# A gather from a table in HBM: more rows fetched one by one, by byte offset, and a wait ahead of every group

## The chip, the cores and the metric

One NeuronCore of a Trainium2 chip runs the whole program. The time is that of the device, in microseconds (us), as a median of several executions; a profile shows one further execution. Engines: TensorE (PE, with its weight loads as PEld), VectorE (DVE), ScalarE (ACT), GpSimd (POOL) and SyncE (SP). SP, ACT and POOL issue DMAs.

## What is computed

A graph layer: 3125 nodes with 160 numbers each (64 scalars, 32 vectors of 3), 53,125 edges.

```python
h = jnp.maximum(_layernorm(x, axis=-1), 0.0)
s, v = h[:, :64], h[:, 64:].reshape(n, 32, 3)
xs, xv = s @ W1_s / 8, einsum("nmc,mk->nkc", v, W1_v) / sqrt(32)
w = silu(edge_embed @ fc_w1 + fc_b1) @ fc_w2 + fc_b2        # 192 weights an edge
xs_e, xv_e = xs[src], xv[src]                               # the gather
msg = products of w, xs_e, xv_e and the edge's 4 numbers
agg = segment_sum(msg, dst)                                 # the scatter
out = agg @ W2 + h @ Wsc, scalars and gates through silu
return x + h + out
```

`dst` is sorted, so the edges of a window of nodes lie together.

## The kernel before, in words

First a stage over nodes makes `table` in HBM: 3125 rows of 160 floats (640 bytes), the products xs and xv of every node. Then the edges are worked through in 416 tiles of 128 edges, 4 tiles to a group q (104 groups), 4 groups u = 0 to 3 to a round i (26 rounds, q = 4i + u). For each group TensorE makes the hidden layer and, from it, the weights; VectorE multiplies weights and gathered rows (`products`, L713 to L726); TensorE scatters the products into a window of 12 nodes, and VectorE adds the window to `agg`. Three rounds behind (LEAD), each round also finishes one tile of 125 nodes: ScalarE copies its columns, TensorE multiplies, ScalarE makes gates (`node_tile`, L596), VectorE adds the input, SP stores it (`store`, L525).

The gathered rows of a tile come in one of three ways:

- POOL issues one indirect DMA for a tile (L576), from the row numbers in `src_sb`. The buffer `gath` has four places, one for each u. Every second group POOL waits for the products that free two places, and for weights (L568 to L570).
- In rounds 1 to 24 the last tile of u = 3 is made from `x` gathered ahead of the loop (`raw`), not from the table.
- The "slow" tiles (`slow`, buffer of its own for each) are fetched row by row, long ahead, one DMA of 640 bytes a row. SP fetches NS = 6 tiles, ROWS = 32 rows in each of rounds 1 to 24 (`fetch`, L529; row numbers go from `slow_i` into registers by `indices`, L532); ScalarE fetches NA = 3 tiles, 18 rows in each of rounds 1 to 22 (`fetch_rows`, L650). SP's tile m is used at round i = SLOW_FROM + m, u = 1: ScalarE waits for it and copies it into `gath` at step u = 0 of that round (L611 to L615), in front of the semaphore that tells TensorE of the hidden layer. ScalarE's tiles are used at u = 2 (L616 to L620). One more short tile, the last of all, has LAST = 5 rows, fetched by SP in round 24.

Each engine works its queue in the order written. SP's in a round: embeddings for u = 0 and 1 (waits for a hidden layer to free the buffer), registers loaded with row numbers, half of the rows, embeddings for u = 2 and 3, the other half, the store of the tile finished in the round before. The store waits for VectorE's residual (`n_res`), and ScalarE's gates of the next tile wait for the store to land (`n_out`, L600). On ScalarE a step is: hidden layer, copies of slow or raw rows, a copy that seeds the weights with their bias (L639, waits for products two groups back), the node tile's part, its row fetches.

Of the kernel before, what the change touches and what calls it, by code (L numbers as in the profile page):

```python
# [11 lines left out]
N = 3125  # L12
E = 53125
D = 160
# [3 lines left out]
TE = 128  # L18
QT = 4
NQ = -(-E // (TE * QT))  # L20
NT = NQ * QT
EP = NT * TE
SLOTS = 4
NI = NQ // SLOTS
# [7 lines left out]
LEAD = 3  # L32
# [11 lines left out]
assert NR % RG == 0  # L44


NS, ROWS = 6, 32
SLOW_FROM = NI - NS
NA, ACT_ROWS = 3, 18
ACT_FROM = NI - NA  # L50
LAST = E - (NT - 1) * TE
FETCHED = [((SLOW_FROM + m) * SLOTS + 1) * QT + QT - 1 for m in range(NS)] + [
# [2 lines left out]
assert NI * SLOTS == NQ and NN * NTN == N and NG * G == NN and NI - LEAD == NN - 2  # L55


def build(nc, x, src_raw, src_t, src_q, dst_t, dst_q, sh_t, emb_t, w1s, w1v, fc1, fb1, fc2, fb2, w2s, w2v, wscs, wscv, out):
    ctx = ExitStack()
    with ctx:  # L60
        def sb(name, shape, dt=F32):
# [2 lines left out]
        def sem(name):  # L64
            return ctx.enter_context(nc.semaphore(name))
# [50 lines left out]
        raw_rstd = sb("raw_rstd", [128, NR])  # L116
        table = nc.dram_tensor("table", [N, D], F32, kind="Internal").ap()

        agg_v = agg[:, 0:N * AC].rearrange("p (n c) -> p n c", c=AC)
        xv = x.rearrange("(t p) d -> p t d", p=NTN)  # L120
        tablev = table.rearrange("(t p) d -> p t d", p=NTN)
# [28 lines left out]
        widest = sbt("widest", [1, 1])  # L150
        s_x = [sem(f"s_x{g}") for g in range(NG)]
        s_raw = [sem(f"s_raw{g}") for g in range(NR // RG)]
        s_slow, s_src, s_rstat, s_rmv, s_rstd2, s_rinv = (sem("s_" + n) for n in ("slow", "src", "rstat", "rmv", "rstd2", "rinv"))
        s_idx, s_dq, s_wn, s_wo, s_oz = (sem("s_" + n) for n in ("idx", "dq", "wn", "wo", "oz"))
        s_pz, s_ident, s_iota, s_zero, s_cact, s_clear = (
# [35 lines left out]
        def node_sp(sp):  # L191
            sp.dma_start(raw_i[:, :], src_raw).then_inc(s_rawi, 16)
            for g in range(NG):
                for lo, hi in ((0, WIDE), (WIDE, NTN)):
                    sp.dma_start(x_sb[lo:hi, g * G:g * G + G, :], xv[lo:hi, g * G:g * G + G, :]).then_inc(s_x[g], 16)
            sp.dma_start(src_sb[:, :], src_t).then_inc(s_src, 16)
            sp.dma_start(dq[:, :, :], dst_q).then_inc(s_dq, 16)
            sp.dma_start(dst_sb[:, :], dst_t).then_inc(s_idx, 16)
            for m, t in enumerate(FETCHED):
                sp.dma_start(slow_i[:, m * TE:m * TE + TE], src_q[t:t + 1, :]).then_inc(s_slow, 16)  # L200
            sp.dma_start(sh_sb[:, :, :], sh_t).then_inc(s_idx, 16)

            sp.wait_ge(s_oz, 1)
            for dst, w in other_loads:
                sp.dma_start(dst, w).then_inc(s_wo, 16)
            for t0, t1, pairs in stores:
                sp.wait_ge(s_sb, pairs)
                for lo, hi in ((0, WIDE), (WIDE, NTN)):
                    sp.dma_start(tablev[lo:hi, t0:t1, :], prod[lo:hi, t0:t1, :]).then_inc(s_tabw, 16)
            sp.wait_ge(s_spread, 1)  # L210
# [75 lines left out]
        def node_dve(dve):  # L286
# [107 lines left out]
            windows()  # L394
            passes_needed()
            output_weights()
            for g in range(1, HEAD_RAW):
                raw_moments(g)
            nc.vector.memset(agg[:, 0:DVE_CLEAR], 0.0).then_inc(s_clear, 1)
# [114 lines left out]
        def passes():  # L514
            with nc.Block() as block:
                @block.sync
                def _(sp):
                    def embeddings(i, u):
                        q = i * SLOTS + u
                        if i > 0:  # L520
                            sp.wait_ge(p_hidps, q - SLOTS + 2)
                        sp.dma_start(emb[0:2 * NB, u:u + 2, :], emb_t[:, q * 2 * TE:(q + 2) * 2 * TE].rearrange(
                            "p (u e) -> p u e", u=2)).then_inc(p_emb[u // 2], 16)

                    def store(t):  # L525
                        sp.wait_ge(n_res, t + 1)
                        sp.dma_start(out[bass.ds(t * NTN, NTN), :], res[of(t)][:, :]).then_inc(n_out, 16)

                    def fetch(m, p, r):  # L529
                        sp.dma_start(slow[p:p + 1, m, :], table[bass.ds(r, 1), :]).then_inc(p_slow[m], 16)  # L530

                    def indices(n0, n1):  # L532
                        return nc.values_load_multi_w_load_instructions(
                            slow_i[0:1, n0:n1], engines=[mybir.EngineType.SP], min_val=0, max_val=N - 1,
                            skip_runtime_bounds_check_because="src lies in [0, N)")[1]

                    for i in range(NI):
                        n0 = ROWS * (i - 1)
                        n1 = min(n0 + ROWS, NS * TE)
                        for u in range(SLOTS):  # L540
                            if u % 2 == 0:
                                embeddings(i, u)
                            if i == 1 and u == 0:
                                sp.wait_ge(s_slow, 16 * len(FETCHED))
                                sp.wait_ge(s_tabw, TABLE_IN)
                            if 0 <= n0 < n1:
                                if u == 0:
                                    idx = indices(n0, n1)
                                for n in range(n0 + ROWS * u // SLOTS, min(n0 + ROWS * (u + 1) // SLOTS, n1)):
                                    fetch(n // TE, n % TE, idx[n - n0])  # L550
                            if i == NI - 2 and u == 0:
                                m = NS + NA
                                for p, r in enumerate(indices(m * TE, m * TE + LAST)):
                                    fetch(m, p, r)
                            if i > LEAD and u == SLOTS - 1:
                                store(i - LEAD - 1)
                    store(NN - 3)
                    store(NN - 2)
                    sp.wait_ge(n_res, NN)
                    sp.dma_start(out[N - NTN:N - NTN + WIDE, :], res[2][0:WIDE, :]).then_inc(n_out, 16)  # L560
                    sp.wait_ge(n_out, 16 * NN + 16)

                @block.gpsimd
                def _(pool):
                    pool.wait_ge(s_tabw, TABLE_IN)
                    for q in range(NQ):
                        u = q % SLOTS
                        if q >= SLOTS and q % 2 == 0:  # L568
                            pool.wait_ge(p_prod, q - SLOTS + 2)
                            pool.wait_ge(p_w, q - 1)  # L570
                        raw_tile = u == SLOTS - 1 and q // SLOTS >= RAW_FROM
                        slow_tile = u == 1 and q // SLOTS >= SLOW_FROM or u == 2 and q // SLOTS >= ACT_FROM
                        for j in range(QT - raw_tile - slow_tile):
                            t = q * QT + j
                            arrived = p_gath[u] if q < NQ - 1 else p_last[j]
                            nc.gpsimd.indirect_dma_start(  # L576
                                gath[:, u, j, :], None, table,
                                bass.IndirectOffsetOnAxis(ap=src_sb[:, t:t + 1], axis=0)).then_inc(arrived, 16)
                    for u in range(SLOTS):
                        pool.wait_ge(p_gath[u], landed(NI - 1 - u // (SLOTS - 1), u))  # L580
                    for j in range(QT - 1):
                        pool.wait_ge(p_last[j], 16)

                @block.scalar
                def _(act):
# [64 lines left out]
                    def fetch_rows(i, u):  # L650
# [4 lines left out]
                            return  # L655
                        if u == 0:
                            if i == 1:
                                act.wait_ge(s_slow, 16 * len(FETCHED))
                                act.wait_ge(s_tabw, TABLE_IN)
                            rows[:] = nc.values_load_multi_w_load_instructions(  # L660
                                slow_i[0:1, NS * TE + n0:NS * TE + n1], engines=[mybir.EngineType.Activation], min_val=0,
                                max_val=N - 1, skip_runtime_bounds_check_because="src lies in [0, N)")[1]
                        for n in range(n0 + ACT_ROWS * u // SLOTS, min(n0 + ACT_ROWS * (u + 1) // SLOTS, n1)):
                            m, p = NS + n // TE, n % TE
                            act.dma_start(slow[p:p + 1, m, :], table[bass.ds(rows[n - n0], 1), :]).then_inc(p_slow[m], 16)

                    def raw_std(g):
                        act.wait_ge(p_rmv, g - HEAD_RAW + 1)
# [20 lines left out]
                def _(dve):  # L689
# [176 lines left out]
                    for i in range(LEAD + 1):  # L866
                        for u in range(SLOTS):
# [2 lines left out]
                                raw_moments(HEAD_RAW + u)  # L870
                            if i == 2 and u < NR // RG - HEAD_RAW:
                                raw_scale(HEAD_RAW + u)
                    with dve.Fori(LEAD + 1, SLOW_FROM) as i:
                        for u in range(SLOTS):
                            step(i, u, i - LEAD)
                    for i in range(SLOW_FROM, NI):
                        for u in range(SLOTS):
                            step(i, u, i - LEAD)
                    dve.wait_ge(p_agg, NT)
# [167 lines left out]
```

## Time and profile before

| | us |
|---|---|
| median of 3 runs | 528.97 (526.73 to 530.21) |
| the profiled execution, its own time | 531.44 |
| its span in the trace | 529.8 |
| PE / PEld / DVE busy | 470.2 / 350.5 / 353.3 |
| ACT / POOL busy | 209.6 / 387.6 |
| mean granted clock of TensorE | 0.95 |

The chain that ended last is POOL 32%, PE 27%, issue 18%, DMA 11%, DVE 5%, SP's queue 3%. Busy times count an engine's own instructions; register instructions and the issue of DMAs from SP and ACT are not in them, so these two queues are read from the timeline. A granted clock of 1.0 is TensorE's 2.4 GHz, 0.5 is 1.2 GHz.

### The profile page before, as it was taken

Reading aid. Unit: us, or ns where it says so; the run is one execution under the profiler, and the core shown is the slowest. Engines: PE = TensorE matmul, PEld = TensorE weight load, DVE = VectorE, ACT = ScalarE, POOL = GpSimd, SP = SyncE. Lnnn points to the kernel's source line nnn. Section 1 sums busy time; section 2 is a strip of 40 time slices with the busy share of each in tenths; the row PEclk is TensorE's granted clock in tenths of the full one; section 3 lists DMA queues with packets and bytes.
Section 4 is the critical chain, followed back from the end, with each engine's and each line's share of the span. In section 5 each row is a group of like instructions: output and inputs, shape, how many; then the busy total and the mean of one; then the engine's idle time right before and its main releaser. Section 6 shows DMA issues by size and latency. Waiting matters only on the chain.

```text
span 529.8 us, 18827 instructions
## 1 busy us (share of the span) xinstructions
PE 470.2 (89%) x5423; PEld 350.5 (66%) x5423; DVE 353.3 (67%) x1235; ACT 209.6 (40%) x422; POOL 387.6 (73%) x419
## 2 busy tenths in 40 slices
PE   6977887998999989899899799888899899999986
PEld 6944555666777766677566577556667576767665
DVE  6987756657377566666666656676666667677763
ACT  4782244334235333333434334244343254343521
POOL 7777777777757777777777777777777777777760
PEclk9989999898599999889999999999899899999995
DMA  9942222222222222222222232322223232222320
GB/s 203 290 130 75 71 75 73 72 79 69 81 60 73 76 79 75 73 76 78 72 76 78 66 82 72 82 69 77 78 70 82 72 82 68 81 76 71 83 68 20
DMA packets 35171, 44.15 MB, mean 83 GB/s; under 512 B 10003, under 2 KB 27553, under 8 KB 35113
## 3 DMA queue, kind: packets, MB, share of 16 engines
q0 software_dynamic: 19488, 33.29, 23.5%
q1 hardware_dynamic: 14447, 9.97, 7.2%
q10 hardware_dynamic: 1178, 0.32, 0.3%
q14 instruction: 45, 0.37, 0.2%
q8 instruction: 13, 0.21, 0.2%
HBM read 39.54 MB, written 4.00 MB: 82 GB/s over the span
## 4 chain that ended last, share of the span: by engine, by line
POOL 32%; PE 27%; issue 18%; DMA 11%; DVE 5%; SPq 3%; DVEq 1%; ACT 1%; ACTq 1%; POOLq 0%
POOL gath L576 28%; DMA gath<-table,src_sb 10%; PE ps L908 9%; PE ps L918 5%; POOL raw L228 4%; PE ps L895 4%; PE ps L913 3%; DVE P L722 3%; SPq L530 2%; PE ps L914 1%; PE ps L901 1%; PE ps L948 1%; PE ps L900 1%; DVEq L745 1%; DVE P L717 1%
## 5 line engine op out<-in xcount | busy, mean ns | idle before, releaser
L576 POOL DMA_INDIRECT gath<-table,src_sb x382 | 362.7, 949 | 119.1 <-issue 108.9
L918 PE MATMUL ps<-S,P 128*64 128x24 f32 x2496 | 169.5, 220 | 0.0
L908 PE MATMUL ps<-fc_sb,hid 128*128 128x384 f32 x416 | 161.7, 514 | 0.4
L918 PEld LDWEIGHTS ps<-S,P 128*64 128x64 f32 x2496 | 158.3, 141 | 0.0
L913 PE MATMUL ps<-S,P 128*64 128x36 f32 x832 | 118.8, 237 | 41.4 <-DVE P L722 31.2
L913 PEld LDWEIGHTS ps<-S,P 128*64 128x64 f32 x832 | 82.0, 139 | 104.0 <-issue 60.6
L717 DVE TENSOR_TENSOR P<-ps,gath 128x512 f32<-128x512 f32 x103 | 71.2, 691 | 116.8 <-DMA gath<-table,src_sb 107.5
L639 ACT COPY ps<-fb_sb 128x768 f32<-128x768 f32 x104 | 83.8, 806 | 106.1 <-DVE P L722 105.9
L914 PE MATMUL ps<-S,P 128*64 128x12 f32 x832 | 108.6, 208 | 0.0
L762 DVE TENSOR_TENSOR agg<-ps,agg 128x48 f32 x412 | 84.4, 205 | 34.5 <-ACT res L602 5.4
L722 DVE TENSOR_TENSOR P<-ps,gath 128x384 f32<-128x384 f32 x206 | 104.3, 548 | 0.0
L609 ACT ACTIVATE hid<-ps,fb_sb 128x256 f32<-128x256 f32 x104 | 49.3, 474 | 137.8 <-issue 74.8
L908 PEld LDWEIGHTS ps<-fc_sb,hid 128*128 128x128 f32 x416 | 78.6, 200 | 35.6 <-issue 6.9
L914 PEld LDWEIGHTS ps<-S,P 128*64 128x64 f32 x832 | 84.0, 142 | 0.0
L895 PE MATMUL ps<-emb,fc_sb 128*128 128x256 f32 x208 | 74.5, 441 | 8.8 <-DMA emb<-emb_t 4.5
L895 PEld LDWEIGHTS ps<-emb,fc_sb 128*128 128x128 f32 x208 | 32.5, 195 | 14.0 <-DMA emb<-emb_t 5.1
L708 DVE TENSOR_TENSOR S<-M,sh_sb 128x192 f32<-128x192 f32 x104 | 37.4, 359 | 0.9
L591 ACT COPY aggT<-agg 128x500 f32<-128x500 f32 x24 | 26.3, 1094 | 18.9 <-DVE agg L762 18.9
L228 POOL DMA_INDIRECT raw<-x,raw_i x24 | 23.2, 968 | 7.2 <-issue 7.2
L702 DVE TENSOR_TENSOR M<-iota,dstrel 128x48 f32<-128x48 f32 x104 | 21.2, 204 | 7.5 <-issue 5.5
L601 ACT ACTIVATE gates<-ps 125x32 f32<-125x32 f32 x25 | 4.9, 197 | 41.6 <-PE ps L948 35.6
L948 PE MATMUL ps<-wo_v,aggT 96*125 96x32 f32 x144 | 19.6, 274 | 0.0
(122 smaller groups left out, 356.3 us busy)
## 6 DMA issues: line engine op xcount, KB each, us to landing
slow<-table SPq DMA_DIRECT2D x773, 0.6 KB
slow<-table ACTq DMA_DIRECT2D x384, 0.6 KB
gath<-table,src_sb POOLq DMA_INDIRECT x382, 2.5
out<-res SPq DMA_DIRECT2D x24, 78.1 KB
x_sb<-x SPq DMA_DIRECT2D x5, 350.0 KB
emb<-emb_t SPq DMA_DIRECT2D x52, 32.0 KB
table<-prod SPq DMA_DIRECT2D x3, 420.0 KB
sh_sb<-sh_t SPq DMA_DIRECT2D x1, 840.0 KB
```

Source lines behind the costliest of these rows:

```text
L228: nc.gpsimd.indirect_dma_start(raw[:, r, :], None, x, bass.IndirectOffsetOnAxis(ap=raw_i[:, r:r + 1], axis=0)).then_inc(s_raw[r // RG], 16)
L576: nc.gpsimd.indirect_dma_start(gath[:, u, j, :], None, table, bass.IndirectOffsetOnAxis(ap=src_sb[:, t:t + 1], axis=0)).then_inc(arrived, 16)
L609: ins = nc.scalar.activation(hid[:, u % 2, :, :].rearrange("p g e -> p (g e)"), hid_ps(u), ACT.Silu, bias=fb1_sb[:, 0:1])
L639: nc.scalar.copy(w_ps(u)[:, :, 0:WN], fb2_sb[:, :].unsqueeze(1).broadcast_to([128, QT, WN])).then_inc(p_seed, 1)
L717: nc.vector.tensor_tensor(pu[:, :, 0:128].rearrange("p j (a m) -> p j a m", a=2), w[:, :, 0:128].rearrange("p j (a m) -> p j a m", a=2), g ...
L722: ins = nc.vector.tensor_tensor(pu[:, :, 128:PC].rearrange("p j (c a m) -> p j c a m", c=NC, a=2)[:, :, :, a, :], w[:, :, lo:lo + V0].unsq ...
L762: nc.vector.tensor_tensor(a, out_ps(u)[:, j, :, :].rearrange("p n c -> p (n c)"), a, ALU.add).then_inc(p_agg, 1)
L895: ins = nc.tensor.matmul(hid_ps(u), fc1_sb[:, :], emb[:, u, :], start=True, stop=True)
L908: ins = nc.tensor.matmul(w_ps(u)[:, 2 * g:2 * g + 2, 0:WN], hid[:, u % 2, g, :], fc2_sb[:, :, :], start=False, stop=True, skip_group_check ...
L913: nc.tensor.matmul(oj[0:64, :, 0:3], pj[:, 64:128], sj[:, :, 1:4], start=True, stop=True)
L914: nc.tensor.matmul(oj[0:64, :, 3], pj[:, 0:64], sj[:, :, 0], start=True, stop=True)
L918: ins = nc.tensor.matmul(oj[64:128, :, c:4:3 - c], pj[:, lo:lo + 64], sj[:, :, 0:2 + c:1 + c], start=(c == 0), stop=(c == NC - 1), skip_gr ...
```

## The change

SP fetches seven tiles in place of six, 36 rows a round in place of 32, through round 25, and loads its row numbers in two halves of 18, one at u = 0 and one at u = 2. ScalarE fetches six tiles in place of three, 32 rows a round in place of 18, through round 24. So four tiles leave POOL: 378 gathers in place of 382. The rounds with slow tiles begin at i = 19 (SP's, u = 1) and i = 20 (ScalarE's, u = 2), before at 20 and 23.

Row numbers are multiplied by 640 once, by VectorE ahead of the loop, and a fetch uses the result as a byte offset into the table seen as bytes. The row numbers arrive by one DMA in place of ten (`src_one`).

POOL waits in front of each group, for the products that free its one place, and for the weights of two groups ago.

```diff
-NS, ROWS = 6, 32
+NS, ROWS = 7, 36
-NA, ACT_ROWS = 3, 18
+NA, ACT_ROWS = 6, 32
+ROW_BYTES = 4 * D
+HALF = ROWS // 2
...
+        table_bytes = table.rearrange("n d -> (n d)").bitcast(mybir.dt.uint8)
+        def slow_row(m, p):
+            return slow[p:p + 1, m, :].bitcast(mybir.dt.uint8)
...
-            for m, t in enumerate(FETCHED):
-                sp.dma_start(slow_i[:, m * TE:m * TE + TE], src_q[t:t + 1, :]).then_inc(s_slow, 16)
+            sp.dma_start(slow_i[:, :], src_one).then_inc(s_slow, 16)
...
+            dve.wait_ge(s_slow, 16)
+            nc.vector.tensor_scalar_mul(slow_i[:, :], slow_i[:, :], float(ROW_BYTES)).then_inc(s_offset, 1)
...
-                        sp.dma_start(slow[p:p + 1, m, :], table[bass.ds(r, 1), :]).then_inc(p_slow[m], 16)
+                        sp.dma_start(slow_row(m, p), table_bytes[bass.ds(r, ROW_BYTES)].unsqueeze(0)).then_inc(p_slow[m], 16)
...
-                        n0 = ROWS * (i - 1)
-                        n1 = min(n0 + ROWS, NS * TE)
                         for u in range(SLOTS):
+                            n0 = ROWS * (i - 1) + HALF * (u // 2)
+                            n1 = min(n0 + HALF, NS * TE)
...
-                                sp.wait_ge(s_slow, 16 * len(FETCHED))
+                                sp.wait_ge(s_offset, 1)
...
-                                if u == 0:
+                                if u % 2 == 0:
                                     idx = indices(n0, n1)
-                                for n in range(n0 + ROWS * u // SLOTS, min(n0 + ROWS * (u + 1) // SLOTS, n1)):
+                                for n in range(n0 + HALF * (u % 2) // 2, min(n0 + HALF * (u % 2 + 1) // 2, n1)):
                                     fetch(n // TE, n % TE, idx[n - n0])
...
-                        if q >= SLOTS and q % 2 == 0:
-                            pool.wait_ge(p_prod, q - SLOTS + 2)
+                        if q >= SLOTS:
+                            pool.wait_ge(p_prod, q - SLOTS + 1)
                             pool.wait_ge(p_w, q - 1)
...
-                            act.dma_start(slow[p:p + 1, m, :], table[bass.ds(rows[n - n0], 1), :]).then_inc(p_slow[m], 16)
+                            act.dma_start(slow_row(m, p), table_bytes[bass.ds(rows[n - n0], ROW_BYTES)].unsqueeze(0)).then_inc(p_slow[m], 16)
```

## Rows read from the trace of the kernel before

**Rows 1.** Costliest groups: line engine op out<-in xcount | busy, mean ns | idle before, releaser

```profile
L576 POOL DMA_INDIRECT gath<-table,src_sb x382 | 362.7, 949 | 119.1 <-issue 108.9
...
L717 DVE TENSOR_TENSOR P<-ps,gath 128x512 f32<-128x512 f32 x103 | 71.2, 691 | 116.8 <-DMA gath<-table,src_sb 107.5
...
L639 ACT COPY ps<-fb_sb 128x768 f32<-128x768 f32 x104 | 83.8, 806 | 106.1 <-DVE P L722 105.9
```

**Rows 2.** Timeline of POOL, two stretches: start, length, what [idle before <-releaser]

```profile
143.67 0.94 POOL L576 DMA_INDIRECT gath<-table,src_sb  x1 [0.30 <-issue]
...
150.04 0.94 POOL L576 DMA_INDIRECT gath<-table,src_sb  x1 [2.92 <-PE ps L908]
...
315.83 0.95 POOL L576 DMA_INDIRECT gath<-table,src_sb  x1 [0.31 <-issue]
317.08 0.95 POOL L576 DMA_INDIRECT gath<-table,src_sb  x1 [0.30 <-issue]
```

**Rows 3.** Timeline of SP's queue, one round: DMAs alone, without register instructions

```profile
303.90 0.28 SPq L527 DMA_DIRECT2D out<-res  x1
...
314.49 6.38 SPq L530 DMA_DIRECT2D slow<-table  x16
322.72 0.28 SPq L527 DMA_DIRECT2D out<-res  x1
```

**Rows 4.** Timeline of SP's queue and of ScalarE, end of the run

```profile
489.31 0.28 SPq L527 DMA_DIRECT2D out<-res  x1
...
492.04 0.20 ACT L601 ACTIVATE gates<-ps 125x32 f32<-125x32 f32 x1 [5.79 <-DMA out<-res]
...
496.64 0.31 ACT L615 COPY gath<-slow 128x160 f32<-128x160 f32 x1
498.76 0.80 ACT L639 COPY ps<-fb_sb 128x768 f32<-128x768 f32 x1 [1.81 <-DVE P L722]
...
505.69 0.20 ACT L601 ACTIVATE gates<-ps 125x32 f32<-125x32 f32 x1 [2.92 <-PE ps L948]
...
510.44 0.80 ACT L639 COPY ps<-fb_sb 128x768 f32<-128x768 f32 x1 [2.41 <-DVE P L722]
```

**Rows 5.** Timeline of TensorE: the weights' matmuls of groups 21 and 57

```profile
142.53 2.77 PE L908 MATMUL ps<-fc_sb,hid 128*128 128x384 f32 x4
...
309.64 1.45 PE L908 MATMUL ps<-fc_sb,hid 128*128 128x384 f32 x4
```

**Rows 6.** One line's instructions, SP's fetches (L530): ns min/median/max, first and last start

```profile
L530 SPq FUSED_REGOPS  x773: 37/37/51, 39.0 to 488.9; - x194
L530 SPq MOVE slow<-table x773: 29/29/38, 39.1 to 489.0; - x194
L530 SPq DMA_DIRECT2D slow<-table x773: 224/228/298, 39.2 to 489.0; - x194
```

**Rows 7.** The same of register loads: SP's (L533), ScalarE's (L660), some alone

```profile
L533 SPq TENSOR_LOAD <-slow_i x25: 805/2392/2492, 37.1 to 475.8; - x25
...
L533 SPq TENSOR_LOAD <-slow_i x1: 2063/2063/2063, 53.4 to 53.4; - x1
...
L533 SPq TENSOR_LOAD <-slow_i x2: 805/1579/2353, 470.1 to 475.8; - x2
...
L660 ACTq TENSOR_LOAD <-slow_i x1: 4494/4494/4494, 301.7 to 301.7; - x1
...
L660 ACTq TENSOR_LOAD <-slow_i x1: 1640/1640/1640, 320.4 to 320.4; - x1
...
L660 ACTq TENSOR_LOAD <-slow_i x1: 1521/1521/1521, 449.2 to 449.2; - x1
```

**Rows 8.** Timeline of SP's queue and VectorE, ahead of the loop and at its start

```profile
8.43 3.01 SPq L200 DMA_DIRECT2D slow_i<-src_q  x10
...
35.77 4.33 DVE L399 MEMSET agg<- 128x5120 f32 x1 [1.02 <-issue]
...
50.90 0.69 DVE L717 TENSOR_TENSOR P<-ps,gath 128x512 f32<-128x512 f32 x1 [2.35 <-DMA gath<-table,src_sb]
```

More of the change, by code:

```diff
@@ L55, with build @@
 assert NI * SLOTS == NQ and NN * NTN == N and NG * G == NN and NI - LEAD == NN - 2
-def build(nc, x, src_raw, src_t, src_q, dst_t, dst_q, sh_t, emb_t, w1s, w1v, fc1, fb1, fc2, fb2, w2s, w2v, wscs, wscv, out):
+def build(nc, x, src_raw, src_t, src_one, dst_t, dst_q, sh_t, emb_t, w1s, w1v, fc1, fb1, fc2, fb2, w2s, w2v, wscs, wscv, out):
     ctx = ExitStack()
@@ L152, in build @@
         s_raw = [sem(f"s_raw{g}") for g in range(NR // RG)]
+        s_offset = sem("s_offset")
         s_slow, s_src, s_rstat, s_rmv, s_rstd2, s_rinv = (sem("s_" + n) for n in ("slow", "src", "rstat", "rmv", "rstd2", "rinv"))
@@ L529, in fetch @@
                     def fetch(m, p, r):
-                        sp.dma_start(slow[p:p + 1, m, :], table[bass.ds(r, 1), :]).then_inc(p_slow[m], 16)
+                        sp.dma_start(slow_row(m, p), table_bytes[bass.ds(r, ROW_BYTES)].unsqueeze(0)).then_inc(p_slow[m], 16)
                     def indices(n0, n1):
                         return nc.values_load_multi_w_load_instructions(
-                            slow_i[0:1, n0:n1], engines=[mybir.EngineType.SP], min_val=0, max_val=N - 1,
+                            slow_i[0:1, n0:n1], engines=[mybir.EngineType.SP], min_val=0, max_val=(N - 1) * ROW_BYTES,
                             skip_runtime_bounds_check_because="src lies in [0, N)")[1]
                     for i in range(NI):
-                        n0 = ROWS * (i - 1)
-                        n1 = min(n0 + ROWS, NS * TE)
                         for u in range(SLOTS):
+                            n0 = ROWS * (i - 1) + HALF * (u // 2)
+                            n1 = min(n0 + HALF, NS * TE)
                             if u % 2 == 0:
@@ L657, in fetch_rows @@
                             if i == 1:
-                                act.wait_ge(s_slow, 16 * len(FETCHED))
+                                act.wait_ge(s_offset, 1)
                                 act.wait_ge(s_tabw, TABLE_IN)
@@ L661, in fetch_rows @@
                                 slow_i[0:1, NS * TE + n0:NS * TE + n1], engines=[mybir.EngineType.Activation], min_val=0,
-                                max_val=N - 1, skip_runtime_bounds_check_because="src lies in [0, N)")[1]
+                                max_val=(N - 1) * ROW_BYTES, skip_runtime_bounds_check_because="src lies in [0, N)")[1]
                         for n in range(n0 + ACT_ROWS * u // SLOTS, min(n0 + ACT_ROWS * (u + 1) // SLOTS, n1)):
                             m, p = NS + n // TE, n % TE
-                            act.dma_start(slow[p:p + 1, m, :], table[bass.ds(rows[n - n0], 1), :]).then_inc(p_slow[m], 16)
+                            act.dma_start(slow_row(m, p), table_bytes[bass.ds(rows[n - n0], ROW_BYTES)].unsqueeze(0)).then_inc(p_slow[m], 16)
                     def raw_std(g):
@@ L872, in _ @@
                                 raw_scale(HEAD_RAW + u)
-                    with dve.Fori(LEAD + 1, SLOW_FROM) as i:
+                    with dve.Fori(LEAD + 1, min(SLOW_FROM, ACT_FROM)) as i:
                         for u in range(SLOTS):
                             step(i, u, i - LEAD)
-                    for i in range(SLOW_FROM, NI):
+                    for i in range(min(SLOW_FROM, ACT_FROM), NI):
                         for u in range(SLOTS):
@@ L1028 @@
         "src_t": src.reshape(NT, TE).T,
-        "src_q": src.reshape(NT, TE),
+        "src_one": src.reshape(NT, TE)[FETCHED].reshape(1, len(FETCHED) * TE),
         "dst_t": dst.reshape(NT, TE).T,
```

## The prediction, made before any run of the change

> **What bounds the kernel now.** I read the page's shares and chain first, then POOL's instructions in order of time, then SP's and ScalarE's queues, because the change adds work to those two. POOL issues 382 gathers and is idle before them almost only for "issue"; VectorE's products wait 107.5 us for those gathers [rows 1]. In the middle of the run one gather starts 1.25 us after the one before (315.83, 317.08, and so through the run) [rows 2], so a round of 15 gathers (i = 1 to 19) takes 18.75 us, one of 14 (i = 20 to 22) 17.5 us and one of 13 (i = 23 to 25) 16.25 us. POOL really stood still once: 2.92 us before 150.04, for weights that TensorE made late [rows 2]. So POOL's count times 1.25 us sets the pace, and moving gathers off it is worth 1.25 us each, as long as nobody else needs a longer round.
>
> The one who comes next is SP's queue. Between one store and the next it does one round: store, embeddings, a load of 32 row numbers into registers, 16 fetches, embeddings, 16 fetches. In [rows 3] the store goes at 303.90 and the last fetch ends at 314.49 + 6.38 = 320.87: 16.97 us of work in a round of 18.8 us. The 1.85 us to the store at 322.72 is all the slack SP has, and it shrinks in the shorter rounds. At i = 24 it has the last tile's five rows to fetch besides and is late: the store goes at 489.31, and ScalarE's gates wait 5.79 us for it to land [rows 4], because `res` has one buffer for tiles 0 to 22.
>
> **The change, part by part.**
>
> *Gathers.* One tile more by SP and three more by ScalarE take four gathers from POOL: 4 x 1.25 = 5.0 us less, if POOL stays the bound.
>
> *POOL's wait in front of each group.* Behind it are only gathers. An even group now waits for one group of products fewer than before, an odd one for weights it did not ask for. The weights of two groups ago are normally done long before: those of group 57 start at 309.64 and take 1.45, so end at 311.09, and POOL starts group 59 at 315.83, 4.7 us later [rows 2, 5]. One place has it the other way: where TensorE is late, POOL starts group 23 at 143.67 while the weights of group 21 end at 142.53 + 2.77 = 145.30. The new wait would cost 1.6 us there, and the 2.92 us stop that follows at 150.04 takes it back [rows 2, 5]. I cost the wait at 0; without that cover it costs 1.6 us.
>
> *One fetch.* Now it is a register multiplication (37 ns), a move (29) and the DMA (228) on SP's queue [rows 6]. Sixteen of them in 6.38 us [rows 3] are (6.38 - 0.23) / 15 = 0.410 us apart, so some 39 ns lie around each of the three. Row number x 160 x 4 becomes a ready byte offset, so the multiplication should go: 0.410 - 0.037 - 0.039 = 0.334 us. Bounds: 0.410 if a multiplication stays, 0.266 if the move goes too. I take 0.334, as the move belongs to the DMA's own tile in the trace and not to the arithmetic.
>
> *Loading row numbers.* This is the part that decides. ScalarE's 22 loads of 18 numbers do not take one time: 4.49 us at 301.7, 1.64 at 320.4, and so on, alternating round by round between these two [rows 7]. What alternates is the address: load i starts at word 768 + 18(i-1), so in every second round it starts 8 bytes off a multiple of 16. SP's loads of 32 all start on such a multiple and take 2.39 us (median). If a load on a multiple takes four words at a time and one off it takes word after word, the counts are 6 accesses (18 words), 8 (32 words), 18 (18 words, off), and 1.64 / 6, 2.39 / 8, 4.49 / 18 are 0.27, 0.30 and 0.25 us each. ScalarE's last load, six words off a multiple, takes 1.52: 0.25 us each again [rows 7]. After the change SP loads 18 words twice a round, at words 36(i-1) and 36(i-1) + 18. The second is always 8 bytes off. So SP pays 1.64 + 4.49 = 6.13 us where it paid 2.38. Bounds: 2 x 1.64 = 3.3 if SP doesn't care, 2 x 4.49 = 9.0 if both are slow. ScalarE's loads of 32 start on multiples and should take about 2.4 us each time.
>
> The Trainium skill (Runtime: NRT & Kernel Launch, Instruction fetch mechanics) says that a register load costs about 200 ns for each register, in bulk too. By it SP's 36 would take 7.2 us in place of 6.13, 1.07 us more in each of 24 rounds, and an estimate of the time would be some 577 us. The trace's 32 numbers in 2.39 us are 75 ns each, so it agrees only with the loads off a multiple (0.25 us each).
>
> *SP's round.* 16.97 - 2.38 + 6.13 + 36 x 0.334 - 32 x 0.410 = 16.97 - 2.38 + 6.13 - 1.10 = 19.6 us. That is more than POOL's 18.75, and 3.4 more than the 16.25 that POOL would need from i = 20 on. With the bounds of the fetch it is 17.2 or 22.4; with cheap loads 16.8.
>
> *What is late then.* SP's store is late, the gates behind it, the next hidden layer on ScalarE's queue, then TensorE's weights. POOL's slack of 4.7 us hides it for some rounds; then the kernel runs at SP's pace. First loads come at 37.1 now and after, as the table sets them [rows 7]. Early rounds run some 0.6 us shorter (loads 2.06 in place of 2.39 [rows 7]): 4 x 19.0 = 76, which is 113. From there i = 5 to 24 are 20 x 19.6 = 392, plus 2.5 for the five rows at i = 24 (0.81 of load [rows 7] and 5 x 0.334): 507.5. Then SP's seventh tile, whose last 32 rows it fetches in the last round: embeddings twice 0.4, load 1.64, 18 x 0.334, load of 14 off a multiple 14 x 0.25 = 3.5, 14 x 0.334, some 0.5 between: 17, so 525 with the landing. Today ScalarE copies the last such tile into the gather buffer at 496.64, 33.2 us before the end. ScalarE's later waits of 1.81, 2.92 and 2.41 us [rows 4] would be used up, so the end comes 26 to 33 us after that copy; I take 27: 552, against a span of 529.8: 22 us more.
>
> *ScalarE.* At SP's prices 32 fetches at 0.334 in place of 18 at 0.410 add 10.7 - 7.4 = 3.3 us a round, and the load saves (1.64 + 4.49) / 2 - 2.4 = 0.7. ScalarE's seed copies wait 105.9 us for products [rows 1], 4 us a round, which hides it; I cost it at 0. Without that cover it is 2.6 us in a round, still hidden behind SP's.
>
> *VectorE.* One multiplication over 1 x 1792 numbers; a fill of 128 x 5120 takes 4.33 us, so about 1.5 us. Groups 2 and on wait 2.35 us for their gather at 50.90, and SP is not ready before 37.1 [rows 7, 8]: hidden; 1.5 us if that wait were gone. SP issues one DMA of row numbers in place of ten (3.01 us [rows 8]), in a stretch where the table's products come later anyway: 0.
>
> **Rivals.**
>
> *SP's load doesn't care for the address.* Then SP's round is 16.8 us and POOL keeps the pace: 5.0 us less. SP is still late in the last round: store(20) about 3 us late, then 15 us for the last rows, so the copy at 496.64 - 5 waits for some 499, 7 us, of which ScalarE's waits above take all but 1 or 2. 529.8 - 5.0 + 1.6 is 526.4. For it: no load of SP is off a multiple now, so nothing shows SP's price. Against it: two sizes and two offsets on ScalarE give one price per access, and SP's 8 accesses cost what ScalarE's 6 do. It decides from two loads under 5.3 us together (SP's round under 18.75) on. This is the other side.
>
> *The fetch loses its move too.* SP's round is 17.3: hidden up to i = 19, then 1 us late in each of four rounds, plus 2.5: some 6 us at the last store, and the last rows come by 503. With 27 us behind them 530, no change.
>
> *The multiplication stays, or both loads are slow.* SP's round is 22.4, 2.8 us more in 24 rounds: 552 + 67 = 619. For it: ScalarE's slow loads show that 0.25 us a register can be paid; against it, no load that starts on a multiple of 16 bytes pays it [rows 7]. The skill's rule above leans this way.
>
> **How the numbers follow.** A profiled execution of 531.44 us stands 2.5 above the median 528.97 of three runs, so I add the difference to the median: 528.97 + 22 = 551. Chances: forecast 0.52; address without effect 0.22 (525.6 with the difference added to the median; 0.09 of it faster by over 1%, if the last round costs nothing and the tail gains a little); move gone too 0.16; 619 0.10. A measurement of this kernel can tell about 1% from no change. Faster by over 1% 0.09, within 1% 0.29 (0.13 and 0.16), slower 0.62. Range: the forecast's own is 540 (SP's round 19.0) to 565 (20.2); with the cases near no change it is 523 to 566, which leaves out 0.10 above and some of the 0.09 below.
>
> **What would show it.** SP's register loads: about 1.6 and 4.5 us in turn; fetches 0.33 us apart with no register multiplication before the move. SP's waits for the residual gone, gates waiting for the store in most rounds, POOL waiting for TensorE's weights in the last third, its gathers no longer 1.25 us apart there. ScalarE waiting for the last slow tile at i = 25. If SP's loads are both near 1.6 us, the forecast is wrong at that step; if SP still waits for the residual in most rounds, it is wrong that SP becomes the bound.

## The result: slower by 2.2%, and the profile after

The changed kernel takes 540.83 us (median of 10 runs, 538.46 to 545.05) against 529.60 (10 runs): a ratio of 1.0221, with a 95% interval of 1.0185 to 1.0256. The forecast was 551, slower, in a range of 523 to 566. The direction and the place, SP's queue, came out; the size is half of what was forecast (11 us, not 22). The profiled execution behind the rows has a span of 543.4 us and a time of its own of 545.35, 4.5 above the median. TensorE's granted clock is no rival for the loss: it is 0.915 to 0.952 over the ten runs, and 0.921 to 0.940 over the eleven of the kernel before that stand beside the first experiments.

First the page of the changed kernel: the chain that ended last, and the groups that answer to [rows 1] (L585 is POOL's gather, L726 VectorE's product, L648 ScalarE's seed copy, L610 its gates).

```profile
PE 28%; SPq 26%; issue 13%; POOL 13%; DMA 5%; DVE 3%; ACTq 1%; DVEq 1%; ACT 0%; POOLq 0%
...
L585 POOL DMA_INDIRECT gath<-table,src_sb x378 | 359.4, 951 | 136.9 <-issue 103.4
L726 DVE TENSOR_TENSOR P<-ps,gath 128x512 f32<-128x512 f32 x103 | 71.2, 691 | 112.2 <-DMA gath<-table,src_sb 88.0
L648 ACT COPY ps<-fb_sb 128x768 f32<-128x768 f32 x104 | 83.9, 807 | 39.4 <-DVE P L731 39.2
```

POOL issues four gathers fewer, yet is idle 136.9 us before them instead of 119.1: what grew is not "issue". SP's queue holds 26% of the chain. ScalarE's seed copies wait 39.2 us where they waited 105.9, so most of the wait that the prediction took as ScalarE's cover is gone from this place. The waits of the changed kernel say what each of the three queues waits for (engine, line, releaser: us in total, times, longest).

```profile
POOL gath L585 <- PE ps L917: 31.0, 33, 6.2
...
SPq L536 <- DVE res L800: 29.8, 4, 21.1
...
ACT gates L610 <- DMA out<-res: 12.7, 4, 6.1
ACT gath L624 <- DMA slow<-table: 6.8, 1, 6.8
```

SP waits for a residual at 4 stores now, two of them behind its last row, where it was 23 times and 73.2 us: at the other stores the residual is ready before SP comes. POOL waits 31.0 us for TensorE's weights, 23.9 of them after 400 us.

One round of SP's queue in the middle of the run answers to [rows 3] (L536 store, L531 embeddings, L539 fetches), and two register loads of this round to [rows 7] (ns min/median/max, first and last start).

```profile
302.18 0.28 SPq L536 DMA_DIRECT2D out<-res  x1
302.51 0.33 SPq L531 DMA_DIRECT2D emb<-emb_t  x1
304.73 5.75 SPq L539 DMA_DIRECT2D slow<-table  x18
310.64 0.33 SPq L531 DMA_DIRECT2D emb<-emb_t  x1
314.98 5.73 SPq L539 DMA_DIRECT2D slow<-table  x18
322.40 0.28 SPq L536 DMA_DIRECT2D out<-res  x1
```

```profile
L542 SPq TENSOR_LOAD <-slow_i x1: 1764/1764/1764, 302.9 to 302.9; - x1
...
L542 SPq TENSOR_LOAD <-slow_i x1: 3878/3878/3878, 311.0 to 311.0; - x1
```

The two loads of 18 numbers cost 1.76 and 3.88 us in turn. From round 5 to round 24 the first takes 1.71 to 2.00 us, 1.84 in the mean, and the second 3.86 to 3.89. The fetches are (5.73 - 0.23) / 17 = 0.324 us apart. The work of the round is 314.98 + 5.73 - 302.18 = 18.53 us where it was 16.97. That is 0.2 us under POOL's 18.75 (rounds 20 to 23, back to back, take 18.5 to 19.1), but far over the 16.25 that POOL needs in the last rounds. There the store falls back. The same queue at the end of the run, then ScalarE and POOL (start, length, what, [idle before <-releaser]):

```profile
473.00 0.28 SPq L536 DMA_DIRECT2D out<-res  x1
...
494.46 0.28 SPq L536 DMA_DIRECT2D out<-res  x1
...
497.09 5.76 SPq L539 DMA_DIRECT2D slow<-table  x18
502.90 0.33 SPq L531 DMA_DIRECT2D emb<-emb_t  x1
506.43 4.44 SPq L539 DMA_DIRECT2D slow<-table  x14
```

```profile
496.95 0.20 ACT L610 ACTIVATE gates<-ps 125x32 f32<-125x32 f32 x1 [6.11 <-DMA out<-res]
...
512.24 0.32 ACT L624 COPY gath<-slow 128x160 f32<-128x160 f32 x1 [6.79 <-DMA slow<-table]
```

```profile
427.09 0.95 POOL L585 DMA_INDIRECT gath<-table,src_sb  x1 [0.30 <-DVE P L731]
...
445.40 0.94 POOL L585 DMA_INDIRECT gath<-table,src_sb  x1 [2.20 <-PE ps L917]
...
464.27 0.94 POOL L585 DMA_INDIRECT gath<-table,src_sb  x1 [0.49 <-issue]
...
482.23 0.94 POOL L585 DMA_INDIRECT gath<-table,src_sb  x1 [1.93 <-PE ps L917]
...
504.85 0.94 POOL L585 DMA_INDIRECT gath<-table,src_sb  x1 [6.17 <-PE ps L917]
```

These are POOL's first gathers of rounds 21 to 25. Up to round 20 nothing is lost: round 19 begins at 393.15, where the kernel before begins it at 394.80, and round 20 takes 16.4 us. Rounds 21 to 24 then take 18.3, 18.9, 18.0 and 22.6 us in place of 16.25.

The store of round 24 goes at 494.46, where the kernel before had it at 489.31 [rows 4]. The gates wait 6.11 us for it, the hidden layer stands behind the gates, and TensorE's weights behind that: POOL stands still for 6.17 us. Then the seventh tile's last 32 rows, which stand behind that store, end at 510.87, and ScalarE copies the tile at 512.24 instead of 496.64 [rows 4]. From there to the end it is 31.2 us.

### The profile page after: what moved, and what is told of

Same layout as the page of the kernel before. It is cut to its first block, busy times and chain, and to the rows that moved or that the text cites. A ratio compares the mean times of both kernels' runs of the same rounds, so it can differ in the third digit from the quotient of the medians.

```text
span 543.4 us, 18730 instructions
## 1 busy us (share of the span) xinstructions
PE 485.4 (89%) x5423; PEld 356.5 (66%) x5423; DVE 355.2 (65%) x1236; ACT 208.6 (38%) x426; POOL 384.7 (71%) x415
## 4 chain that ended last, share of the span: by engine, by line
PE 28%; SPq 26%; issue 13%; POOL 13%; DMA 5%; DVE 3%; ACTq 1%; DVEq 1%; ACT 0%; POOLq 0%
SPq L539 16%; POOL gath L585 13%; PE ps L917 9%; SPq L542 9%; PE ps L927 5%; DMA gath<-table,src_sb 5%; PE ps L904 4%; PE ps L922 3%; DVE P L731 2%; PE ps L957 1%; PE ps L923 1%; SPq L531 1%; PE ps L910 1%; PE ps L950 1%; ACTq L674 1%
## 5 line engine op out<-in xcount | busy, mean ns | idle before, releaser
L585 POOL DMA_INDIRECT gath<-table,src_sb x378 | 359.4, 951 | 136.9 <-issue 103.4
L917 PE MATMUL ps<-fc_sb,hid 128*128 128x384 f32 x416 | 173.6, 545 | 0.0
L726 DVE TENSOR_TENSOR P<-ps,gath 128x512 f32<-128x512 f32 x103 | 71.2, 691 | 112.2 <-DMA gath<-table,src_sb 88.0
L771 DVE TENSOR_TENSOR agg<-ps,agg 128x48 f32 x412 | 84.4, 205 | 44.8 <-ACT res L611 16.4
L917 PEld LDWEIGHTS ps<-fc_sb,hid 128*128 128x128 f32 x416 | 82.8, 211 | 40.0 <-issue 11.5
L648 ACT COPY ps<-fb_sb 128x768 f32<-128x768 f32 x104 | 83.9, 807 | 39.4 <-DVE P L731 39.2
L904 PE MATMUL ps<-emb,fc_sb 128*128 128x256 f32 x208 | 76.8, 453 | 20.0 <-ACT gath L641 10.7
L610 ACT ACTIVATE gates<-ps 125x32 f32<-125x32 f32 x25 | 4.9, 196 | 42.8 <-PE ps L957 30.1
L957 PE MATMUL ps<-wo_v,aggT 96*125 96x32 f32 x144 | 19.5, 274 | 0.0
```

The source lines that it names most:

```text
L585: nc.gpsimd.indirect_dma_start(gath[:, u, j, :], None, table, bass.IndirectOffsetOnAxis(ap=src_sb[:, t:t + 1], axis=0)).then_inc(arrived, 16)
L648: nc.scalar.copy(w_ps(u)[:, :, 0:WN], fb2_sb[:, :].unsqueeze(1).broadcast_to([128, QT, WN])).then_inc(p_seed, 1)
L726: nc.vector.tensor_tensor(pu[:, :, 0:128].rearrange("p j (a m) -> p j a m", a=2), w[:, :, 0:128].rearrange("p j (a m) -> p j a m", a=2), g ...
L771: nc.vector.tensor_tensor(a, out_ps(u)[:, j, :, :].rearrange("p n c -> p (n c)"), a, ALU.add).then_inc(p_agg, 1)
L904: ins = nc.tensor.matmul(hid_ps(u), fc1_sb[:, :], emb[:, u, :], start=True, stop=True)
L917: ins = nc.tensor.matmul(w_ps(u)[:, 2 * g:2 * g + 2, 0:WN], hid[:, u % 2, g, :], fc2_sb[:, :, :], start=False, stop=True, skip_group_check ...
```

## The experiments

The theory: SP's queue is what became late, by the slow second load of each round and by the seventh tile's last rows in round 25. The rivals: ScalarE's queue with its 32 rows (rival 1), the last tile's arrival alone (rival 2), POOL's wait in front of every group (rival 3). Ratios are against the kernel before, on the same chip.

**Both loads of a round on a multiple of 16 bytes.**

```diff
-HALF = ROWS // 2
+FIRST = 20
...
-    n0 = ROWS * (i - 1) + HALF * (u // 2)
-    n1 = min(n0 + HALF, NS * TE)
+    n0 = ROWS * (i - 1) + FIRST * (u // 2)
+    part = FIRST if u < 2 else ROWS - FIRST
+    n1 = min(n0 + part, NS * TE)
...
```

> The changed kernel with SP's 36 rows of a round split 20 and 16 instead of 18 and 18, so that both register loads of a round start on a multiple of 16 bytes; 36 fetches, seven tiles and everything else stay. Theory (SP's queue is what became late; the second load of a round is 3.87 us where the first is 1.75 to 1.95): both loads take about 1.6 to 2.2 us, none 3.9, SP's round falls from 18.9 us to about 17, the last rounds lose less, and the time falls from 541 to about 527 to 533. Rival 1 (ScalarE's queue, with 8 fetches a step and a load of 32 rows, makes hid and with it the weights late): SP's loads shrink but the time stays at 538 to 542. Rival 2 (only the last tile's arrival and the last store chain cost): SP ends some 30 us earlier on its fetches, so the time falls too, by at most the 6.8 us that ScalarE's copy waits for the slow tile, to about 534.

Measured: 536.14 us, ratio 1.0046 (1.0002 to 1.0089). The loads of this kernel, its end on SP and ScalarE (L625 is the copy of SP's slow tile here), and POOL's first gathers of rounds 21 and 25:

```profile
L542 SPq TENSOR_LOAD <-slow_i x51: 799/1213/1789, 38.0 to 499.4; - x51
```

```profile
490.28 0.28 SPq L536 DMA_DIRECT2D out<-res  x1
...
500.45 3.81 SPq L539 DMA_DIRECT2D slow<-table  x12
```

```profile
506.46 0.32 ACT L625 COPY gath<-slow 128x160 f32<-128x160 f32 x1 [4.97 <-DMA slow<-table]
```

```profile
433.76 0.95 POOL L586 DMA_INDIRECT gath<-table,src_sb  x1 [0.56 <-issue]
...
500.05 0.97 POOL L586 DMA_INDIRECT gath<-table,src_sb  x1 [0.30 <-issue]
```

No load takes over 1.79 us, and 1.75 of the 2.21 points are gone with the same fetches, tiles and gathers. So the address of the loads cost some 9 us of the 11. Rival 1 falls. POOL's rounds 21 to 24 take 66.3 us in sum where the changed kernel's take 77.8 (427.09 to 504.85): 5.3 us of this gain lie in rounds 21 to 23, ahead of the last store and the last tile, so rival 2 isn't the whole of the loss. What remains is a wait of 4.97 us for the last slow tile: its rows stand behind the store of round 24, which goes at 490.28. The share that rival 2 had is real, and the time is above the 527 to 533 that the theory gave.

**POOL's wait as it was.**

```diff
-    if q >= SLOTS:
-        pool.wait_ge(p_prod, q - SLOTS + 1)
+    if q >= SLOTS and q % 2 == 0:
+        pool.wait_ge(p_prod, q - SLOTS + 2)
```

> The changed kernel with POOL's wait as it was, in front of every second group only. Theory (SP's queue): nothing changes, 541 within 1%. Rival 3 (the wait in front of every group keeps POOL idle: 31.0 us in 33 waits on the scatter now, 9.6 in 23 before): those waits shrink to about 10 us and the time falls to about 525 to 532.

Measured: 544.04 us, ratio 1.0234 (1.0193 to 1.0275). POOL's idle for the weights (L917, which the expectation calls the scatter) is 21.4 us in 15 waits instead of 31.0 in 33, and the time did not fall: POOL waits because the weights are late, not because it looks more often. Rival 3 falls.

**ScalarE's part undone.**

```diff
-NA, ACT_ROWS = 6, 32
+NA, ACT_ROWS = 3, 18
```

> The changed kernel with ScalarE's part undone: three tiles and 18 rows a round on ScalarE as before, so POOL gathers 381 tiles; SP's seven tiles and 36 rows, the byte offsets and POOL's wait in front of every group stay. Theory (SP's queue): SP's round stays at about 18.9 us and the time at 538 to 545, since three gathers of 1.25 us given back to POOL are hidden behind what is late on SP. Rival 1 (ScalarE's queue): the time falls back to 527 to 532.

Measured: 542.55 us, ratio 1.0210 (1.0168 to 1.0253). The loss stays when ScalarE's part is gone, so it isn't ScalarE's.

**SP's part undone.**

```diff
-NS, ROWS = 7, 36
+NS, ROWS = 6, 32
```

> The changed kernel with SP's part undone: six tiles and 32 rows a round on SP, in two loads of 16 rows that both start on a multiple of 16 bytes; ScalarE's six tiles and 32 rows, the byte offsets and POOL's wait in front of every group stay (POOL gathers 379 tiles). Theory (SP's queue): SP's round falls to about 15 us, below POOL's, POOL is the bound again with three gathers fewer than in the kernel before, and the time is 523 to 530. Rival 1 (ScalarE's queue): the time stays at 538 to 542. Rival 3 (POOL's wait): it stays at 536 or more.

Measured: 529.90 us, ratio 0.9944 (0.9921 to 0.9968). With SP back at six tiles, and its two loads of 16 on multiples, the rest of the change is a small gain.

**The kernel before, its list moved by 8 bytes.** The disputed price by itself.

```diff
-slow_i = sb("slow_i", [1, len(FETCHED) * TE], I32)
+slow_i = sb("slow_i", [1, len(FETCHED) * TE + 2], I32)
...
-    slow_i[0:1, n0:n1], engines=[mybir.EngineType.SP], ...
+    slow_i[0:1, 2 + n0:2 + n1], engines=[mybir.EngineType.SP], ...
```

> The kernel before with the list of row numbers moved by two words (8 bytes) in its buffer, and nothing else: each of SP's loads of 32 rows then starts 8 bytes behind a multiple of 16 instead of on one. ScalarE's loads of 18 rows, which alternated, swap places. Theory (the address makes a register load slow): SP's loads go from 2.39 us to 32 times the 0.215 us a word that the changed kernel showed, 6.9 us, SP's round from about 17 us to about 21.5 us, above POOL's 18.75, and the time from 529 to 570 to 590. Rival (the load's length or its place in the queue, not its address): loads stay at 2.4 us and the time at 529 within 1%.

Measured: 594.87 us, ratio 1.1207 (1.1159 to 1.1255). SP's loads (L533) and the chain of this kernel:

```profile
L533 SPq TENSOR_LOAD <-slow_i x25: 1327/6827/7085, 39.6 to 541.2; - x25
```

```profile
SPq 58%; PE 22%; issue 14%; DMA 3%; DVE 2%; ACT 0%; DVEq 0%
```

Two words of offset make a load of 32 numbers 6.83 us instead of 2.39, which is 0.213 us a number, the same price as 3.88 / 18 = 0.215. (ScalarE's slow and fast loads only swap rounds.) SP's queue holds 58% of the chain, and SP waits for a residual at 3 stores instead of 23. The time lies 5 us above the upper end of what was expected; the granted clock of the profile is 0.859, 0.950 before, and how much of the 64 us lies in that is not shown.

**The byte offsets alone, in the kernel before.** The core of the edit:

```diff
+    nc.vector.tensor_scalar_mul(slow_i[:, :], slow_i[:, :], float(ROW_BYTES)).then_inc(s_offset, 1)
...
-    sp.dma_start(slow[p:p + 1, m, :], table[bass.ds(r, 1), :])
+    sp.dma_start(slow_row(m, p), table_bytes[bass.ds(r, ROW_BYTES)].unsqueeze(0))
```

> The kernel before with the byte offsets alone: one multiplication on VectorE, no register multiplication in front of a fetch; six tiles and 32 rows a round on SP, three and 18 on ScalarE, POOL's wait in front of every second group. Theory (POOL sets the time of the kernel before, and SP has room): a fetch goes from 0.41 us to 0.32 us, SP's round falls by about 2.8 us, its waits for the residual grow by some 60 us in sum, and the time stays at 530 within 1%. Rival (SP's queue was part of the bound before): the time falls by 1% or more.

Measured: 529.58 us, ratio 0.9975 (0.9948 to 1.0002); SP's waits for the residual are 123.5 us instead of 73.2. A cheaper fetch buys SP room, and SP's room was not what set the time.

**Forty rows a round in two loads of 20.** The seventh tile is complete in round 23.

```diff
-NS, ROWS = 7, 36
+NS, ROWS = 7, 40
```

> The changed kernel with 40 rows a round on SP, in two loads of 20 that both start on a multiple of 16 bytes, so that the seventh tile is fetched by round 23 instead of round 25. Theory: the last tile's wait of 5 us that is left with 20 and 16 rows a round goes, but SP's round of about 17.5 us is longer than POOL's 16.4 us in rounds 20 to 22, so some 0 to 3 us come back there: 526 to 531. If the last tile's wait is not what is left, the time stays at 533 or more.

Measured: 528.55 us, ratio 0.9960 (0.9926 to 0.9994). From 1.0046 it falls by 0.9 points, 4.6 us, about the wait of 4.97 us that the kernel with 20 and 16 rows had. From POOL's first gather of round 25 to the end of the span it is 29.6 us here and some 34 there. So seven tiles and four more rows a round are no loss once the loads are cheap and the last rows come early.

**Forty rows, then 28.**

```diff
+PARTS = [(20, 20)] * 19 + [(16, 12)] * 5 + [(0, 0)]
...
-    n0 = ROWS * (i - 1) + HALF * (u // 2)
-    n1 = min(n0 + HALF, NS * TE)
+    part = PARTS[i - 1][u // 2] if i else 0
+    n0 = sum(a + b for a, b in PARTS[:max(i - 1, 0)]) + (PARTS[i - 1][0] if i and u > 1 else 0)
+    n1 = min(n0 + part, NS * TE)
...
```

> The changed kernel with SP's rows put where SP has room: 40 a round (20 and 20) up to round 19, 28 a round (16 and 12) in rounds 20 to 24, all loads on a multiple of 16 bytes, the seventh tile fetched by round 24. Theory: SP's round is about 17.5 us under POOL's 18.75, then about 13.5 us under POOL's 16.4, so SP is late nowhere, POOL sets the time with four gathers of 1.25 us fewer than before, and the time is 524 to 528, under that of the kernel before. If something else than SP's queue eats the gathers saved, it stays at 530 or more.

Measured: 529.12 us, ratio 0.9943 (0.9900 to 0.9986), above the 524 to 528 that the theory gave. It can't be told from the kernel with 40 rows in every round, so SP's longer round in rounds 20 to 22 costs nothing that is seen.

**Six tiles on SP, the slow loads left in.**

```diff
-NS, ROWS = 7, 36
+NS, ROWS = 6, 36
```

> The changed kernel with six tiles on SP instead of seven, and its 36 rows a round in two loads of 18, the second of them off a multiple of 16, as they are. SP's round stays at 18.9 us but its rows end in round 22 instead of round 25, so it is late in rounds 20 to 22 only; POOL gathers 379 tiles. Theory (the loss is SP's round of 18.9 us against POOL's 16.4 us in rounds 20 to 25, and the seventh tile's last rows): what is late by round 22, some 3 to 6 us, is hidden or won back in rounds 23 to 25, and the time is 527 to 533. Rival (the slow load costs in every round, through the store and the gates, not only at the end): 536 or more.

Measured: 528.58 us, ratio 0.9964 (0.9922 to 1.0006). The chain of this kernel, and SP's queue where its rows end:

```profile
SPq 52%; PE 16%; issue 14%; POOL 12%; DMA 3%; DVE 1%; ACTq 1%; ACT 0%; DVEq 0%; POOLq 0%
```

```profile
415.67 0.28 SPq L536 DMA_DIRECT2D out<-res  x1
...
434.60 0.28 SPq L536 DMA_DIRECT2D out<-res  x1
...
436.59 3.86 SPq L539 DMA_DIRECT2D slow<-table  x12
...
448.12 0.28 SPq L536 DMA_DIRECT2D out<-res  x1
```

SP's round is as long as in the changed kernel (18.93 us between the first two stores), the slow loads are all there, and SP's queue holds 52% of the chain. The loss is nil. A round of 18.9 us beside POOL's 18.75 costs nothing up to i = 19. From round 20 on POOL's rounds take 16.2 to 16.5 us: what SP is late in rounds 20 and 21 doesn't reach POOL, and after 440.45 SP has no rows left but the last tile's five. So the slow load alone isn't the loss, nor the seventh tile alone (0.9960 above): it is the two together, late on SP from round 19 on and seen on POOL in rounds 21 to 25.

**Forty rows once more, with two variants that differ by one thing each.**

> The kernel with 40 rows a round in two loads of 20 once more, beside the two kernels that differ from it by one thing, since they are told apart by less than one per cent. Theory: 0.991 to 0.998 of the kernel before, four gathers of 1.25 us in 530 being 0.991.

Measured: 527.92 us, ratio 0.9958 (0.9923 to 0.9992).

The first variant has POOL's wait as it was, by the diff of the second experiment.

> The kernel with 40 rows a round, with POOL's wait in front of every second group only. Here POOL sets the time, so a price of the wait would be seen. Theory (the wait costs nothing: it is 0.3 us in 32 places now against 0.3 us in 22 and one of 2.9 us before, and as many issue times are less): the same as with the wait in front of every group, within 0.4%. Rival (the wait costs up to 3 us): faster by 0.5%.

Measured: 529.06 us, ratio 0.9963 (0.9929 to 0.9997). No price of the wait is seen where POOL has the say either.

The second has three tiles on ScalarE, by the diff of the third.

> The kernel with 40 rows a round, with ScalarE's part undone: three tiles and 18 rows a round on ScalarE, so POOL gathers 381 tiles instead of 378. Theory (once SP is not late, POOL's gathers count again): slower than with six tiles on ScalarE by three gathers of 1.25 us, 3.75 us or 0.7%, that is about the time of the kernel before or 1 us under it. Rival (ScalarE's part brings nothing): the same as with six tiles.

Measured: 528.66 us, ratio 0.9962 (0.9931 to 0.9993). This missed the theory: three gathers more should have cost 3.75 us, 0.7%, and nothing is seen. POOL's timelines, the first gather of rounds 19 and 25, first with six tiles on ScalarE, then with three, then of the kernel before:

```profile
396.55 0.94 POOL L585 DMA_INDIRECT gath<-table,src_sb  x1 [0.43 <-issue]
...
495.55 0.95 POOL L585 DMA_INDIRECT gath<-table,src_sb  x1 [0.30 <-issue]
```

```profile
391.77 0.95 POOL L585 DMA_INDIRECT gath<-table,src_sb  x1 [0.30 <-DVE P L731]
...
494.45 0.95 POOL L585 DMA_INDIRECT gath<-table,src_sb  x1 [0.30 <-issue]
```

```profile
394.80 0.95 POOL L576 DMA_INDIRECT gath<-table,src_sb  x1 [0.30 <-issue]
...
498.78 0.95 POOL L576 DMA_INDIRECT gath<-table,src_sb  x1 [0.30 <-DVE P L722]
```

The stretch takes 99.0, 102.7 and 104.0 us: in it every gather saved is worth its 1.25 us (3.7 for three, 5.0 for four). But the first kernel came into it 4.8 us later than the second, out of rounds that have the same gathers in both. 2.8 of these lie in three rounds: 4, 13 and 18 take 20.0, 19.5 and 19.8 us in the first, at a granted clock of 0.65 to 0.66, and 18.8 to 18.9 in the second. The other profile of the same 40-row kernel has no such round and comes in at 394.19, still 2.4 us later than the second. So part of the gap is TensorE's clock; whether ScalarE's 32 rows make the rest is not settled. Rounds 1 to 18 take 338.2 to 341.4 us in the four profiles with 18 rows a round on ScalarE and 339.3 to 343.5 in the nine with 32 (the kernel with the moved list left out), which leans that way and overlaps.

## Why the prediction was right, and where it was wrong

**The loads of row numbers (mechanism right, size off).** The prediction read from ScalarE's loads in [rows 7] that a load which starts off a multiple of 16 bytes goes word by word, and that SP's second load would. Undoing the address alone took 9 of the 11 us away, and making it in the kernel before cost 64 us. On a multiple, 16 numbers take 1.17 us in the kernel with 20 and 16 rows and 20 take 1.39 in the one with 40, 0.29 and 0.28 for each four, and off it the price of a number is the same at 18 and at 32: the prediction's reading fits both, though no run shows the accesses themselves. The term was mis-sized: the pair was put at 1.64 + 4.49 = 6.13 us and measured 1.84 + 3.88 = 5.7 in the mean. SP pays 0.215 us a number where ScalarE's row gave 0.25. The rule of the Trainium skill that the prediction cited (Runtime: NRT & Kernel Launch, Instruction fetch mechanics: some 200 ns a register, in bulk too) stands close to these 0.215 us; on a multiple SP's 32 numbers take 2.39 us, 75 ns each, and there the measurement decides. The 577 us that the prediction worked out from the rule for the whole kernel were not seen.

**The fetch (right within 0.01 us).** Multiplication gone, move still there, 0.324 us apart where 0.334 was forecast.

**SP's round (the step that failed, by its size).** Forecast 19.6 us; the first loads of rounds 5 and 24 start at 114.0 and 473.7, so 19 rounds take 18.93 each, with what waits for the residual lie in them. The loads give 0.4 of the difference and the fetches 36 x 0.010 = 0.36; the rest is 0.1 the other way. The forecast's own range of 540 to 565 began at a round of 19.0, so the round lies outside it; that the time lies just inside, at 540.83, is the luck of a longer tail (below). These 0.7 us sit on an edge, for POOL's round is 18.75. At 19.6 SP falls behind from i = 5 on, which is what the prediction summed up; at 18.9 it keeps step up to i = 18 and falls behind only in the last rounds, from i = 19 on, where POOL has fewer gathers. The store of round 24, forecast for 507.5, went at 494.46: 13.0 us early, and 19 x 0.67 is 12.7. "Then the kernel runs at SP's pace" held for POOL's rounds 21 to 25, not for the run. So the gates waited for the store in 4 rounds, not in most.

**The last rows and the tail.** The last 32 rows were put at 17 us with the landing, and the copy came 17.8 us after the store. The end was put 27 us after the copy, within 26 to 33, and came after 31.2: 4 us more. So the profiled span of 543.4 is the forecast's 552, less 12.8 on SP, plus 4.2 behind it: two misses that cancel in part. The profile stands 4.5 us above the median, not the 2.5 that the forecast took off, which is another 2.0 of the miss in the median.

**POOL's wait, 0.** Right: nothing in either comparison, with SP late (1.0234 beside 1.0221) and without (0.9963 beside 0.9958).

**ScalarE, 0.** Right for this kernel: undoing its part leaves 1.0210. Its loads of 32, forecast at 2.4 us, take 2.13. What the step left out is that its three gathers bring nothing that the medians show.

**VectorE, hidden.** The multiplication, put at about 1.5 us, took 1.08; SP's first load began at 38.3 instead of 37.1. In the kernel before, the byte offsets by themselves cost nothing that is seen (0.9975).

**Four gathers, 5.0 us less if POOL stays the bound.** SP's lateness ate them here. Where SP isn't late the medians show 0.9958, 2.2 us of the 5.0, though the rounds from 19 to 25 show all of it in one profile. The term was put too high. The rest goes in the rounds ahead of 19, in part in those at a low clock; why they are longer stays open.

**The rival on the other side.** "SP's load doesn't care for the address" was priced at 526.4, with 1 or 2 us left of ScalarE's wait for the last tile. The kernel with both loads on multiples is that case in effect, and has a span of 534.1. ScalarE waited 4.97 us, and between this kernel and the one with 40 rows, where that wait is gone, lie 4.6 us: the waits behind it took next to nothing back. That is 3.4 of the 7.7 us by which the price was too low; the rest lies largely ahead of it, for this kernel's round 19 begins at 397.42, 2.6 us after that of the kernel before, and takes 19.7 us at a granted clock of 0.65, where 14 gathers need 17.5.

## What to carry to other kernels

Let every piece of a list that is loaded into registers start on a multiple of 16 bytes: 20 and 16 rows instead of 18 and 18 were worth 9 us here, and cost nothing. Weigh a queue by the length of its round against the bound's in each stage, and by where its last item is needed, not by its share of the chain: 52% of the chain was free where the rounds were equal, and 26% cost 11 us where the bound's round was shorter and the last rows came in the last round. When two rounds lie within some per cent of each other, carry both sides through the forecast, since 0.7 us a round there was half of the loss predicted. Versions that beat both kernels exist, by under 1%: 40 rows a round in two loads of 20 (0.9958, 0.9923 to 0.9992), and SP's part undone with the rest kept (0.9944, 0.9921 to 0.9968).

## What the runs showed of the hardware that was not expected

- The price of a number that is loaded off a multiple was 0.215 us on SP (3.88 us for 18, 6.83 for 32). On ScalarE it was 0.25 in most rounds of the kernel before (4.49 for 18 [rows 7]), and 0.22 to 0.23 in the kernel with the moved list (4.02 to 4.07 for 18, but for the first load), so it isn't fixed by the engine alone.
- SP's loads on a multiple aren't all alike: in the first profile of the kernel with 40 rows the second load of 20 in a round takes 1.38 to 1.43 us, and the first, which stands behind a store from round 5 on, 1.5 to 1.8 there. The first load of 18 took 1.76 in the round shown of the changed kernel, where ScalarE's took 1.64 [rows 7].
- In the thirteen profiles without the moved list, each of rounds 1 to 18 that took over 19.3 us had a granted clock of 0.66 or less, a mean of its two levels of 1.2 and 2.4 GHz; two rounds at 0.64 took only 19.1 and 19.2 us.
